# A kernel of 34 software-pipelined turns: the first two and the last one written out without the items that belong to no sequence

## The chip, the core and the metric

The kernel runs on one core of a Trainium2 chip, with its engines TensorE (PE, with its weight loads PEld), VectorE (DVE), ScalarE (ACT), GpSimd (POOL) and SyncE (SP, which issues the DMAs). The metric is the device time of one execution in microseconds. 2% of it, 136 us, is about what counts as a change below.

## What is computed

32 sequences of 512 tokens with 256 channels go through two layers, each attention and then a feed-forward part, all with layer norm before and a residual behind. All is float32.

```python
x = L0_attn_x                                   # (32, 512, 256)
x = x + _L0_attn_ref(_layernorm(x), ...)        # causal, 16 heads of 16, low-rank q/k/v with gelu and rope
x = x + _L0_ffn_ref(_layernorm(x), ...)         # router, top 2 of 8; 4 experts of 256 -> 128 -> 256; conv of 4 taps
x = x + _L1_attn_ref(_layernorm(x), ...)        # plain attention, 16 heads of 16
x = x + _L1_ffn_ref(_layernorm(x), ...)         # gelu(x @ input_patterns.T), mean over tokens, three top-k stages
```

The last part gives one row of 256 for each sequence, which is added to all its tokens. Only its first product (512 tokens by 2048 patterns, Gelu, sum over tokens) is done for each sequence; the rest is done for all 32 at once, at the end.

## The kernel before

After a preparation (weights are split in a high and a low part) one loop of TURNS = B + BEHIND - 1 = 34 turns runs on each of the five engines (`Fori(0, TURNS)`). The loop is a software pipeline over sequences: in turn b, the entry of sequence b (load, norm 0, compressed q/k/v, rope, the scores of the first half of the heads) stands beside layer 0's attention and feed-forward part of sequence b - 1, layer 1's attention of sequence b - 2, and the last projection, norm 3, the store and the pattern products ("fills") of sequence b - 3.

TABLE lists the 273 items of a turn in one order, which all engines follow: `s` are scores for the row maxima (TensorE writes, VectorE reduces), `t` the scores in the other direction (TensorE writes, ScalarE takes the exponential), `pv` the weighted sum of values, `h` and `n` the copy and normalisation of heads, `m` the row maxima turned (copied by ScalarE, stored by SP into q_stack), `y` and `o` the output projection, `stats`, `var`, `xh`, `turn` a layer norm and the transposition of its result, `c`, `qc`, `kc`, `qr`, `qs`, `kr`, `ks`, `v`, `qk` the projections, `split` the split of q or k before its store, `load` the reading back of q and k from DRAM by 12 DMAs, `g`, `u`, `hid`, `down` the experts, `router` and `route` the routing, `taps` and `conv` the convolution, `relu` and `simple` the two simple experts, `fills` the pattern products. Digits are layer, half of the heads, and place in it; t00000 is the first item of TensorE in a turn.

Behind the @ stands the PSUM bank of the item's result. Seven banks make a ring. Before TensorE writes a bank, wait_free (line 466) has it wait until the reader of the last use of that bank (before, line 222) is done. Readers count themselves in ring_read_act and ring_read_dve, TensorE counts what it has written in ring_filled. All other orders are semaphores too, each with a fixed number of steps in a turn (Signal, line 235), so a wait in turn b is for b times that number plus a place.

In turns 0, 1 and 2 the items of the sequences before the first one, and in turn 33 those behind the last one, run as well, on zeros, on sequence numbers taken modulo 32 or on what lies in memory; their results are overwritten or never read. Behind the loop a block without loop (line 1237) finishes sequence 31, and build_patterns makes the last part.

## Time and profile before

| | |
|---|---|
| time, median of 2 runs | 6820.05 us (6816.12 to 6823.98) |
| the profiled execution | 6834.54 us, span 6832.7 us |
| TensorE busy | 6087.8 us, 89%, 41361 matmuls |
| VectorE busy | 4984.2 us, 73% |
| ScalarE busy | 3299.2 us, 48% |
| POOL busy | 1132.2 us, 17% |
| DMA | 514.21 MB, 75 GB/s |

The loop lasts from 39.5 us to 6301.3 us of the span. Behind it come the last steps of sequence 31 and from about 6360 us the top-k stages and the final sum. The profile is of one execution, which took 14.5 us longer than the median.

### The profile page before, as it was taken

The page shows a single profiled execution, that of the slowest core. Times are in us where ns is not written, and L with a number is a line of the kernel's source. Part 1 is how long each engine was busy: PE and PEld are TensorE (multiplying, and loading weights), DVE is VectorE, ACT ScalarE, POOL GpSimd, SP SyncE. Part 2 cuts the span into 40 slices and gives each one's busy share as a digit, 9 for nine tenths or more (in the row PEclk, how much of TensorE's full clock was granted, in tenths as well). Part 3 has the DMA queues.
Part 4 walks back from the last instruction along what each step waited for, and adds up shares of the span by engine and source line. Part 5 has one row for each costly group of instructions (what it writes and reads, how often), then busy time and mean ns, then how long its engine had stood idle before and what let it go on. Part 6 is the DMA issues. An engine that isn't in the chain of part 4 may idle for free. (4 is left out here: it accounts for less than half of the span.)

```text
span 6832.7 us, 126309 instructions
## 1 busy us (share of the span) xinstructions
PE 6087.8 (89%) x41361; PEld 3681.8 (54%) x41361; DVE 4984.2 (73%) x8724; ACT 3299.2 (48%) x5279; POOL 1132.2 (17%) x885
## 2 busy tenths in 40 slices
PE   7999999999999999999999999999999999999122
PEld 4555555555555555555555555555555555555001
DVE  6766777777777767777777777767776777777778
ACT  3545555555545545555555555545555555554000
POOL 2111111111111111111111111111111111111000
PEclk9998999999999989999999999999998999999555
DMA  4333332333333333333333333323333333332213
GB/s 116 79 73 73 76 70 59 71 73 79 70 79 74 75 73 79 73 77 69 65 70 72 76 78 70 79 70 79 79 73 73 77 69 70 66 71 69 107 37 123
DMA packets 288929, 514.21 MB, mean 75 GB/s; under 512 B 35856, under 2 KB 91664, under 8 KB 287632
## 3 DMA queue, kind: packets, MB, share of 16 engines
q1 hardware_dynamic: 288144, 504.43, 32.5%
q8 instruction: 409, 6.70, 0.4%
q14 instruction: 376, 3.08, 0.2%
HBM read 303.22 MB, written 196.61 MB: 73 GB/s over the span
## 5 line engine op out<-in xcount | busy, mean ns | idle before, releaser
L847 DVE TENSOR_REDUCE neg_max<-ring 128x2 f32<-128x1024 f32 (+3 forms) x2176 | 2161.0, 1020 | 929.9 <-PE ring L1094 616.5
L674 ACT ACTIVATE probs<-ring 128x1024 f32<-128x1024 f32 (+3 forms) x2176 | 1808.3, 865 | 1198.9 <-PE ring L1062 620.7
L1109 PE MATMUL ring<-q_stack,k_stack 50*128 50x512 f32 (+3 forms) x4352 | 957.3, 448 | 227.9 <-issue 143.3
L1028 PE MATMUL o_bank<-probs,values 128*32 128x512 f32 (+3 forms) x8712 | 1037.3, 559 | 15.2 <-ACT probs L674 12.8
L1051 PE MATMUL ring<-xt,wf 128*128 128x512 f32 x2240 | 1022.5, 600 | 0.7 <-ACT xt L1269 0.7
L1094 PE MATMUL ring<-k_stack,q_stack 48*128 48x512 f32 (+3 forms) x4352 | 891.5, 433 | 84.2 <-DMA k_stack<-qk_dram 37.0
L1109 PEld LDWEIGHTS ring<-q_stack,k_stack 50*128 50x128 f32 x4352 | 418.3, 194 | 774.9 <-issue 378.4
L626 POOL TENSOR_TENSOR rstd<-var_eps,half_neg 128x4 f32<-128x4 f32 x136 | 138.3, 1017 | 4033.9 <-DVE var_eps L902 4033.9
L1094 PEld LDWEIGHTS ring<-k_stack,q_stack 48*128 48x128 f32 x4352 | 401.6, 189 | 631.7 <-issue 199.5
L706 ACT ACTIVATE ring<-ring 128x512 f32<-128x512 f32 x544 | 316.6, 582 | 820.1 <-PE ring L1051 820.1
L1051 PEld LDWEIGHTS ring<-xt,wf 128*128 128x128 f32 x2240 | 414.8, 190 | 465.2 <-issue 403.0
L1012 PE MATMUL ring<-xt_hi,wh 128*128 128x512 f32 x1224 | 524.9, 429 | 0.0
L1012 PE MATMUL ring<-xt_lo,wh 128*128 128x512 f32 x1224 | 483.4, 395 | 0.0
L1012 PE MATMUL ring<-xt_hi,wl 128*128 128x512 f32 x1224 | 483.2, 395 | 0.0
L1062 PEld LDWEIGHTS ring<-mask_k,shifted 64*128 64x128 f32 x4352 | 420.3, 211 | 19.5
L1062 PE MATMUL ring<-mask_k,shifted 64*128 64x64 f32 (+1 forms) x4352 | 411.7, 271 | 0.0
L1062 PEld LDWEIGHTS ring<-mask_q,shifted 64*128 64x128 f32 x4352 | 382.4, 192 | 16.2
L642 POOL TENSOR_TENSOR full<-full,cols 128x512 f32<-128x512 f32 (+3 forms) x340 | 370.4, 1089 | 26.6
L1062 PE MATMUL ring<-mask_q,shifted 64*128 64x128 f32 (+1 forms) x4352 | 352.6, 241 | 0.0
L1486 PE MATMUL ps<-ident,chosen 32*128 32x32 f32 x40 | 4.8, 290 | 362.8 <-DVE chosen L1421 314.3
L1028 PEld LDWEIGHTS o_bank<-probs,values 128*32 128x32 f32 x8712 | 185.6, 111 | 258.8 <-issue 170.6
L1012 PEld LDWEIGHTS ring<-xt_hi,wh 128*128 128x128 f32 x1224 | 223.1, 182 | 150.9 <-issue 37.0
(192 smaller groups left out, 8868.5 us busy)
## 6 DMA issues: line engine op xcount, KB each, us to landing
qk_dram<-qk SPq DMA_DIRECT2D x272, 512.0 KB, 3.3
q_stack<-qk_dram SPq DMA_DIRECT2D x816, 128.0 KB, 4.1
k_stack<-qk_dram SPq DMA_DIRECT2D x816, 128.0 KB, 6.2
out<-x_in SPq DMA_DIRECT2D x35, 512.0 KB, 2.9
res_dram<-xr SPq DMA_DIRECT2D x34, 512.0 KB, 9.0
x_in<-in_x SPq DMA_DIRECT2D x34, 512.0 KB, 5.0
xr<-in_x SPq DMA_DIRECT2D x34, 512.0 KB, 4.3
x_in<-res_dram SPq DMA_DIRECT2D x34, 512.0 KB, 3.2
```

Of the source, the lines that this page charges most:

```text
L626: nc.gpsimd.tensor_tensor(rstd[:, :], var_eps[:, :], half_neg[:, :], ALU.pow)\
L642: nc.gpsimd.tensor_tensor(out_, in0, in1, how).then_inc(conv_step.sem, 1)
L674: nc.scalar.activation(probs[:, u % 2, 2 * jp:2 * jp + 2, q0:S], pair(use)[:, :, q0:S], ACT.Exp, scale=SCALE).then_inc(freed(use), 1)
L706: nc.scalar.activation(bank(use), bank(use), ACT.Gelu, accum_out=acts_sum[:, use[1], bass.ds(b, 1)]).then_inc(freed(use), 1)
L847: nc.vector.tensor_reduce(neg_max[:, hf, g, qt, :, at], pair(use)[:, :, 0:keys], AX.X, ALU.max, negate=True).then_inc(freed(use), 1)
L1012: last = nc.tensor.matmul(dst, l, r, start=n == 0, stop=n == len(terms) - 1)
L1028: last = nc.tensor.matmul(o_bank[32 * j:32 * j + 32, q0:S], values[:, layer, kt, h * VW:h * VW + 32], probs[:, u % 2, j, q0:S], start=kt = ...
L1051: last = nc.tensor.matmul(dst, wf[:, cc, n * P:(n + 1) * P], xt3[:, cc, :], start=cc == 0, stop=cc == CC - 1)
L1062: last = nc.tensor.matmul(banks[:, side, c:c + n], lhs, mask[r, a:a + n], start=False, stop=n_part == 1)
L1094: last = nc.tensor.matmul(pair(use)[:, side, 0:keys], q_stack[r, hf, pr, qt * P:(qt + 1) * P], k_stack[r, hf, pr, 0:keys], start=True, sto ...
L1109: last = nc.tensor.matmul(pair(use)[:, side, q0:S], k_stack[r, hf, pr, kt * P:(kt + 1) * P], q_stack[r, hf, pr, q0:S], start=True, stop=la ...
L1486: last = nc.tensor.transpose(ps[:, 4, k * B:(k + 1) * B], chosen[:, k * P:(k + 1) * P], ident[0:B, 0:B])
```

## The change

FIRST = 2 turns ahead of the loop and LAST = 1 turn behind it are written out for each engine, and the loop runs over the 31 turns between. In a turn that is written out b is a number, and an item is left out where `lives` says that its sequence is none of the 32. In its place the engine owes the semaphore steps that the item would have made; before its next item that stays, `settle` waits until those semaphores stand at the value that the order demands, and adds all steps owed at once. Before it does, TensorE also waits for the banks of the items passed, as if it had written them, and the readers wait until TensorE has passed the last one of theirs. `before` now looks over items that are left out. In the loop nothing changes, and turn 2, which holds items of no sequence as well, stays in it.

```diff
 BEHIND = 3
+FIRST, LAST = 2, 1
 TURNS = B + BEHIND - 1
...
+ITEM = {u: i for i in ORDER for u in uses_of(i)}
...
+EARLIEST = {0: ("x_load", "c", "low_c", "qc", "kc", "qr", "qs", "kr", "ks", "turned", "split"),
+            1: ("xr_load", "logits", "router", "route", "g", "u", "hid", "down", "conv", "taps", "relu", "simple"),
+            2: ("qk", "res", "res_load"), 3: ("out", "fills")}
+NORM_BEHIND = {0: 0, 1: 1, 2: 2, 3: 3}
...
+def behind(item):
+
+    kind, *i = item
+    for n, kinds in EARLIEST.items():
+        if kind in kinds:
+            return n
+    if kind in ("stats", "var", "xh", "turn"):
+        return NORM_BEHIND[i[0]]
+    if kind == "bias":
+        return 1 + i[0]
+    if kind == "v":
+        return 2 * i[0]
+    if kind in ("y", "o"):
+        return 1 + 2 * i[0]
+    if kind in ("pv", "h", "n"):
+        return 1 + i[0] + (item in (("pv", 1, 1, 1, TT - 1), ("h", 1, 1, 1), ("n", 1, 1, 1)))
+    if kind == "t":
+        return 1 + i[0]
+    if kind in ("s", "load"):
+        return 2 if i[0] else i[1]
+    assert kind == "m"
+    return 2 if i[0] else int(i[1:] != [0, 0])
+
+
+def lives(b, item):
+
+    return not isinstance(b, int) or 0 <= b - behind(item) < B
+
...
-def before(use):
+def before(use, b):
 
     found = {}
     for k in banks_of(use):
         n = USE[use] - 1
-        while k not in banks_of(RING[n % len(RING)]):
+        while k not in banks_of(RING[n % len(RING)]) or n >= 0 and not lives(b, ITEM[RING[n]]):
             n -= 1
         last = RING[n % len(RING)]
...
-                turns = [before(use)[who] for use in uses if who in before(use)]
+                turns = [before(use, b)[who] for use in uses if who in before(use, b)]
...
+        def steps_of(who, item):
+
+            kind, *i = item
+            if who == "pe":
+                return {"filled": len(uses_of(item)), pv_done: int(kind == "pv")}
+            if who == "act":
+                return {ring_read["act"]: sum(reader_of(u) == "act" for u in read_at(item)),
+                        heads_made: int(kind == "h"), o_hi_made: int(kind == "y"),
+                        xt_hi_made: CC * int(kind == "turn" and i[0] != 3), rope_gelu: int(kind == "turned"),
+                        tanh_made: int(kind == "g"), hidden_hi: int(kind == "hid"),
+                        relu_made: int(item == ("relu", TT - 1)), qk_hi_made: int(kind == "qk")}
+            if who == "dve":
...
+            if who == "pool":
+                return {rstd_made: int(kind == "var"), biased: int(kind == "bias"),
+                        conv_step: conv_step.per * int(kind == "taps"), simple_added: int(kind == "simple")}
...
+        class Course:
+
+
+
+            def __init__(self, eng, who, b):
+                self.eng, self.who, self.b = eng, who, b
+                self.made = {qk_hi_made: 4} if who == "dve" else {}
+                self.owed = {}
+                self.passed = []
+
+            def settle(self):
+
+                if self.passed:
+                    if self.who == "pe":
+                        wait_free(self.eng, self.b, *self.passed)
+                    else:
+                        wait_full(self.eng, self.b, self.passed[-1])
+                self.passed = []
+                for sig, n in self.owed.items():
+                    at = self.made.get(sig, 0)
+                    if sig == "filled":
+                        self.eng.wait_ge(ring_filled, (self.b + 1) * len(RING) + at)
+                        self.eng.sem_inc(ring_filled, n)
+                    else:
+                        self.eng.wait_ge(sig.sem, sig.after(self.b, at))
+                        self.eng.sem_inc(sig.sem, n * sig.step)
+                    self.made[sig] = at + n
+                self.owed = {}
+
+            def skips(self, item):
+
+                if not isinstance(self.b, int):
+                    return False
+                steps = {sig: n for sig, n in steps_of(self.who, item).items() if n}
+                if lives(self.b, item):
+                    self.settle()
+                    for sig, n in steps.items():
+                        self.made[sig] = self.made.get(sig, 0) + n
+                    return False
+                for sig, n in steps.items():
+                    self.owed[sig] = self.owed.get(sig, 0) + n
+                if self.who == "pe":
+                    self.passed += uses_of(item)
+                elif self.who in READ_BY:
+                    self.passed += [u for u in read_at(item) if reader_of(u) == self.who]
+                    emitted[self.who] += steps.get(ring_read[self.who], 0)
+                return True
...
+        def run(eng, turn):
+
+            for b in range(FIRST):
+                turn(b)
+            with eng.Fori(FIRST, TURNS - LAST) as b:
+                turn(b)
+            for b in range(TURNS - LAST, TURNS):
+                turn(b)
...
         @block.sync
         def _(sp):
-            with sp.Fori(0, TURNS) as b:
+            def turn(b):
...
-                for here, (kind, *i) in enumerate(ORDER):
+                course = Course(sp, "sp", b)
+                for here, item in enumerate(ORDER):
+                    kind, *i = item
+                    if course.skips(item):
+                        continue
                     if kind == "qk":
...
+                course.settle()
+
+            run(sp, turn)
...
```

The other engines' blocks change as SP's does. SP's rows at the start of the pipeline, before: the loop begins with load01, the reading back of q and k into q_stack and k_stack (q_stored and k_stored count their stores).

```order
L464 ISA [waits ring_filled]
L564 DMA q_stack<-qk_dram 16x4x512 [waits q_stored]
L564 DMA q_stack<-qk_dram 16x4x512 x5
L571 DMA k_stack<-qk_dram 16x4x512 [waits k_stored]
L571 DMA k_stack<-qk_dram 16x4x512 x5
L464 ISA
L579 DMA q_stack<-max_rows_sb 2x2x512 [waits ring_read_act]
L579 DMA q_stack<-max_rows_sb 2x2x512
L464 ISA
L584 ISA [waits ring_read_dve]
L584 DMA out<-x_in 128x4x256
```

And with the change, in turn 0, which is now a stretch of its own:

```order
L723 DMA x_in<-in_x 128x4x256 [waits stacked1,max_rows,x_stored,q_stored,k_stored,stacked0,res_stored,xh_made]
L662 DMA qk_dram<-qk 128x2x512 [waits xr_loaded,res_loaded,stacked1,max_rows,qk_lo_made]
L662 DMA qk_dram<-qk 128x2x512 [waits qk_lo_made] x3
L692 DMA q_stack<-qk_dram 16x4x512 [waits max_rows,ring_filled,q_stored]
L692 DMA q_stack<-qk_dram 16x4x512 x5
L699 DMA k_stack<-qk_dram 16x4x512 [waits k_stored]
L699 DMA k_stack<-qk_dram 16x4x512 x5
L707 DMA q_stack<-max_rows_sb 2x2x512 [waits max_rows,ring_read_act]
L707 DMA q_stack<-max_rows_sb 2x2x512
```

The load of x, which stood behind two rounds of loads, six stores and the DMAs of three `m` before, is the first DMA, then come the four stores of the splits and load00.

TensorE's rows in the last third of turn 33: before, between two exponential items (L1109) of layer 1 stand a score item (L1094) and the router's product (L1012) of another sequence:

```order
L1094 MATMUL ring<-k_stack,q_stack 128x512 [waits ring_read_dve]
L1094 MATMUL ring<-k_stack,q_stack 128x512
L464 REGISTER_ALU
L1109 MATMUL ring<-q_stack,k_stack 128x512 [waits ring_read_act]
L1109 MATMUL ring<-q_stack,k_stack 128x512
L464 REGISTER_ALU
L1012 MATMUL ring<-xt_hi,wh 8x512 [waits ring_read_dve]
L1012 MATMUL ring<-xt_lo,wh 8x512
L1012 MATMUL ring<-xt_hi,wl 8x512
L1012 MATMUL ring<-xt_hi,wh 8x512
L1012 MATMUL ring<-xt_lo,wh 8x512
L1012 MATMUL ring<-xt_hi,wl 8x512
```

And with the change, at the same place (L1250 is a score item, L1265 an exponential one, L1188 the transposition of heads):

```order
L1250 MATMUL ring<-k_stack,q_stack 128x512 [waits ring_read_act]
L1250 MATMUL ring<-k_stack,q_stack 128x512
L1265 MATMUL ring<-q_stack,k_stack 128x512 [waits ring_read_act]
L1265 MATMUL ring<-q_stack,k_stack 128x512
L1188 MATMUL ring<-ident,heads 128x128 [waits ring_filled,ring_read_act,ring_read_dve,heads_made]
L1188 MATMUL ring<-ident,heads 128x128 x3
L1265 MATMUL ring<-q_stack,k_stack 128x512 [waits ring_read_dve,ring_filled,ring_read_act]
L1265 MATMUL ring<-q_stack,k_stack 128x512
L1265 MATMUL ring<-q_stack,k_stack 128x512 [waits ring_read_dve,ring_read_act]
L1265 MATMUL ring<-q_stack,k_stack 128x512
```

The products between are gone, and the first matmul behind each place waits for ring_filled and the readers besides.

## Rows read from the trace of the kernel before

**Rows 1.** The page: its head, and the granted TensorE clock in 40 slices.

```profile
span 6832.7 us, 126309 instructions
...
PEclk9998999999999989999999999999998999999555
```

**Rows 2.** Turns 0, 1, 33: length; busy PE, PEld, DVE, ACT, POOL; PEclk, DMA.

```profile
39.50:221.10 181.60, 173.24 (x1206) 105.22 (x1206) 134.15 (x247) 97.44 (x155) 32.48 (x25) 0.99 0.38 79
221.10:401.80 180.70, 172.92 (x1206) 105.21 (x1206) 133.92 (x247) 96.26 (x154) 32.48 (x25) 0.97 0.33 74
...
6123.50:6301.30 177.80, 173.88 (x1206) 105.81 (x1206) 132.08 (x245) 95.05 (x153) 32.50 (x25) 0.97 0.32 72
```

**Rows 3.** The same view for four stages of turn 1 and three of turn 33.

```profile
221.10:235.50 14.40, 14.32 (x108) 9.32 (x108) 6.50 (x21) 7.31 (x11) 3.39 (x2) 0.71 0.37 60
235.50:284.00 48.50, 47.03 (x470) 34.13 (x468) 39.67 (x79) 25.25 (x41) 4.36 (x3) 1.00 0.48 132
284.00:343.00 59.00, 57.99 (x249) 30.03 (x247) 43.70 (x65) 26.11 (x52) 1.02 (x1) 1.00 0.27 64
343.00:397.90 54.90, 53.58 (x386) 31.73 (x384) 42.00 (x82) 36.25 (x50) 23.70 (x19) 1.00 0.24 32
...
6123.50:6170.30 46.80, 46.34 (x414) 33.82 (x414) 30.77 (x70) 22.11 (x34) 4.43 (x3) 0.88 0.46 99
6170.30:6231.20 60.90, 59.95 (x310) 32.02 (x312) 44.97 (x67) 25.51 (x56) 3.34 (x2) 1.00 0.33 89
6231.20:6301.30 70.10, 67.58 (x484) 39.98 (x484) 56.35 (x110) 47.44 (x64) 24.73 (x20) 1.00 0.20 40
```

**Rows 4.** DMAs by line, median us to landing; load10 of turn 33, then s1000.

```profile
k_stack<-qk_dram SPq DMA_DIRECT2D x816, 128.0 KB, 6.2
...
x_in<-in_x SPq DMA_DIRECT2D x34, 512.0 KB, 5.0
...
6157.67 3.64 SPq L564 DMA_DIRECT2D q_stack<-qk_dram  x6
6161.35 2.77 SPq L571 DMA_DIRECT2D k_stack<-qk_dram  x6
...
6170.47 0.50 PE L1094 MATMUL ring<-k_stack,q_stack 48*128 48x512 f32 x2 [0.21 <-ACT probs L674]
```

**Rows 5.** Groups of instructions, shapes apart: count, busy us, mean ns, idle before.

```profile
L626 POOL TENSOR_TENSOR rstd<-var_eps,half_neg 128x4 f32<-128x4 f32 x136 | 138.3, 1017 | 4033.9 <-DVE var_eps L902 4033.9
...
L761 DVE BATCH_NORM_STATS2 stats<-x_in 128x6 f32<-128x256 f32 x272 | 98.6, 415 | 2.3
...
L939 DVE TENSOR_TENSOR qk<-full,qk 128x512 fp32r<-128x512 f32 x136 | 94.1, 692 | 4.6
```

**Rows 6.** The same view; then one item of fills on the timeline (start, length).

```profile
L847 DVE TENSOR_REDUCE neg_max<-ring 128x2 f32<-128x1024 f32 x1360 | 1628.7, 1221 | 809.6 <-PE ring L1094 616.5 <-PE ring L1062 188.9
L674 ACT ACTIVATE probs<-ring 128x1024 f32<-128x1024 f32 x1360 | 1345.8, 1026 | 807.4 <-PE ring L1109 543.0 <-PE ring L1062 258.6
...
6227.41 3.70 PE L1051 MATMUL ring<-xt,wf 128*128 128x512 f32 x8
```

**Rows 7.** Timeline: first matmuls of turn 32, a wait in turn 2; window after it.

```profile
5941.72 0.79 PE L1109 MATMUL ring<-q_stack,k_stack 50*128 50x512 f32 x2 [4.59 <-issue]
...
449.46 0.50 PE L1094 MATMUL ring<-k_stack,q_stack 48*128 48x512 f32 x2 [1.90 <-DMA k_stack<-qk_dram]
...
450.00:460.00 10.00, 9.95 (x76) 6.88 (x72) 6.71 (x14) 4.71 (x8) 1.88 (x2) 0.56 0.54 192
```

**Rows 8.** Timeline of TensorE: two matmuls that follow each other in one product.

```profile
6224.13 0.39 PE L1012 MATMUL ring<-xt_hi,wh 128*128 128x512 f32 x1
...
6224.36 0.39 PE L1012 MATMUL ring<-xt_lo,wh 128*128 128x512 f32 x1
```

**Rows 9.** DMA queues that bring instructions: packets, MB, share of 16 engines.

```profile
q8 instruction: 409, 6.70, 0.4%
q14 instruction: 376, 3.08, 0.2%
```

More of the change, by code:

```diff
@@ L615, in _, with turn @@
         def _(pool):
-            with pool.Fori(0, TURNS) as b:
+            def turn(b):
                 def add_bias(at):
@@ L754, in _, with turn @@
                             .then_inc(qk_hi_made.sem, 1)
+                course.settle()
+            run(act, turn)
         @block.vector
         def _(dve):
-            with dve.Fori(0, TURNS) as b:
+            def turn(b):
                 def take_stats(src, ts):
@@ L1223, in _ @@
                         channels(item, W_QK1 + k * E + hf * P, 2 * E)
+                course.settle()
+            run(pe, turn)
         layers.close()
```

37 lines of the change are left out of this document (34 added, 3 removed).

## The prediction

> **What bounds the kernel now.** I read the page's slices first: TensorE's granted clock is at or just under full speed as long as the loop runs, and half in the tail [rows 1]. Then I cut the loop into its 34 turns, which are easy to find because TensorE stands idle before each. Turn 0 takes 181.6 us, turn 1 180.7 us and turn 33 177.8 us, together 540.1 us. In turn 1 TensorE is busy 172.9 us, VectorE 133.9 and ScalarE 96.3 [rows 2]. The early turns cost as much as any other, though most of their items work on memory that holds no sequence. Inside a turn TensorE is full in every stage [rows 3], so a turn now ends when TensorE's list ends. The question is what ends a turn when most of that list is gone.
>
> **What the change removes.** By the rule of EARLIEST, turn 0 keeps 39 of 273 items (156 of 1206 matmuls), turn 1 keeps 150 (758 matmuls) and turn 33 keeps 123 (448 matmuls, with all eight fills). I laid the items of a turn over its 1206 matmuls [rows 2] and added, for the items that stay, the distance from an item's first matmul to the next item's. TensorE's work so measured is 20 us in turn 0, 85 in turn 1 and 88 in turn 33. The same on VectorE gives 31, 84 and 60 us; on ScalarE 5, 44 and 56 us. If TensorE's list still ended the turns they would shrink to 31 (VectorE's), 85 and 88 us and the kernel would win 540 - 204 = 336 us. That is a floor nobody reaches: what stays is one long chain of dependences whose gaps the removed items filled. So I follow the chain.
>
> **Turn 0** is one chain. x arrives 5.0 us after its issue [rows 4]. Then come four statistics of 0.42, the root on POOL 1.0 [rows 5], four normalisations of the same size and small steps: about 6 us. Turning and splitting x, the first product, its Gelu with a table load and the split of its result: about 8. Ten VectorE steps of about 0.7 [rows 5] and eight of about 0.4 for rope, splits and values take 10 at best. Here the new waits bite: qr, qs, kr, ks and v00 each follow skipped items, and before the next one TensorE waits for the reader of the last one's bank, so a product (six matmuls 0.23 apart, 1.4 [rows 8]) and its reader (0.7 to 1.4) alternate instead of overlapping: 20 rather than 10, and some 5 more at half clock. Then load00: its 12 issues took 6.5 us in turn 33, and the last landing costs 6.2 [rows 4]: 13. Then 15 score items, read by VectorE in 0.42 to 1.22 us each, the largest in [rows 6]: about 14 with TensorE one or two ahead. Sum 5 + 6 + 8 + 25 + 13 + 14 = 71, less some 4 for steps that overlap: **67 us**.
>
> **Turn 1** by the four stages of [rows 3]. To the first score item of the second half: 14.4 us before; it hangs on load01, 6.5 + 6.2 us [rows 4], so 13. To item c: 48.5 us before, of which 30 us of TensorE stay; exponentials and pv wait for each other, one fifth more, and one visit to the low clock: 39. From c to turn1: 59.0 before. What stays is serial (c, Gelu, qc, kc, rope, n011, y, o, root, xh1): 29 us step by step, 34 with the new waits and the clock. From turn1 to the end: VectorE is busy 42.0 us of 54.9 there before [rows 3] and nearly all of it stays (routing, experts, 15 score items), with the relu, POOL, VectorE tail at its end: 54. Sum **140 us**.
>
> **Turn 33** by the three stages of [rows 3]. Up to the first s1000: 46.8 before. In the trace the q loads start at 6157.67, the k loads at 6161.35, and s1000 runs at 6170.47, 12.8 us after the first [rows 4]. Those loads wait for qk01, which can come some 6 us earlier: 41. Scores and fills: 60.9 before. 27 score items of 1.22 us on VectorE [rows 6] are 33 us; eight fills of 3.7 us [rows 6] and the scores' own 0.35 are 39 on TensorE, and during a fill at most three score pairs lie ready in PSUM, so neither covers the other wholly: 49, and 5 for the clock: 54. Exponentials to the end: 70.1 before. 32 of 1.03 us on ScalarE [rows 6] with six small copies of about 0.6 are 37; the first wait on the last scores, 3; last pv and start, 3; eleven places where TensorE must first see the exponential just issued being read, 5; clock, 5: 53. Sum **148 us**.
>
> **Edges.** Turns 0 and 1 no longer jump back. Before such a turn TensorE is idle for 4.59 us [rows 7]. That is already in my turns; the entry into the loop is new and costs between 0 and those 4.59: I take 2. Leaving the loop replaces one jump: nothing.
> The Trainium skill (Advanced Engine Details and Errata, Control Flow Timing) gives about 51 ns for an unconditional branch and 108 ns for a compare-and-branch. By that the entry would cost nothing and the sum would be 2 us lower; the trace does not agree with it as the price of a jump back, since its row shows 4.59 us.
>
> **Sum.** Before 540.1; after 67 + 140 + 148 + 2 = 357; won 183 us. The profiled execution took 6834.5 us (span 6832.7), so 6651.5; the median of the runs is 14.5 lower than the profiled one: **6637 us**. The loop's other 31 turns and the tail are instruction for instruction the same. The new semaphore steps cost nothing of their own: they stand where an engine waits anyway, and what they cost by their waits is in the turns (17 us in all: 10 in turn 0, 2 in turn 1, 5 in turn 33). DMAs that are gone were no one's wait, so their removal is priced at nothing; they shorten the landings a little.
>
> **Rivals.**
> *The clock holds.* Without my clock terms (5 in turn 0, 11 in turn 1, 15 in turn 33) and with half of those waits, the three turns take 357 - 31 - 9 = 317 us: 6820 - 223 = 6597. For it: the loop runs at full clock for 170 us on end. Chance 0.15.
> *The clock falls and stays down.* After each jump the clock is low (0.71 over the first 14.4 us of turn 1 [rows 3]), and a wait of only 1.90 us for k_stack was followed by a window at 0.56 [rows 7]. So gaps far smaller than those of the short turns cost speed, and a pair of matmuls then takes 0.79 instead of 0.50 us [rows 7]. If half of TensorE's 85 and 88 us run at 1.2 GHz and two thirds of the extra lie on the path, 58 us take the place of the 26 of clock in turns 1 and 33: 357 - 26 + 58 = 389, won 151, 6669. If all of it runs slow and all is on the path, 173 us do: 504, and 6784. I give 0.2 to the first and 0.04 to the second, which is within 2%. The Trainium skill (TensorE: Matmul & The Clock Gate, Part 1) says that the low clock is the engine's default state and that its own work releases it; by that rule sparse turns are what must not be made, and the trace agrees in kind.
> *The turns hang on their chains and do not shrink.* If turns 1 and 33 keep their length because each stage's end is set by transfers and readers that stay, only turn 0 wins, 115 us: 6705. Against it: in [rows 3] no stage has VectorE or ScalarE busy over 82%. Chance 0.04.
> *Slower, by instruction fetch.* Code outside of the loop has to be brought in once more. The two instruction queues moved 409 + 376 packets in the span [rows 9], about 23 a turn; the straight turns hold about 1.1 turns of work, some 26 packets. If each cost a stop of 4.59 us, 119 us come back: 6756. At over 7.0 us (183 / 26) the change would lose, and at 11.2 us each (a landing of k_stack and one of x, one after the other [rows 4]) it would end at 6928. Against it: 9.8 MB for 126309 instructions [rows 1, 9] is 77 bytes for each one executed, so the loop's body is fetched in every turn already, and inside of a turn no such stops stand: TensorE is busy all but 3.9 of turn 1's 176.8 us up to its last item [rows 3]. Chance 0.02 for slower, 0.01 for 6756.
> *It does not do what it says* (the engines walk in lockstep through skipped items, so a turn is as long as before) is the third of these with turn 0 too: under 0.01.
>
> **How the numbers follow.** My forecast has 0.53; with the two neighbours on its sides it makes 0.88, all faster by over 2%. 2% is 136 us, about what a measurement of this kernel can tell from no change: 6684. Faster also has part of the spread of the low clock case; the rest, with the two cases within 2%, gives 0.07, and slower 0.02. Range 6595 to 6690: from the case that the clock holds to past the one with half the matmuls slow.
>
> **What would show it.** The loop's first t00000 (the first exponential item of turn 2) should start near 39.5 + 67 + 142 = 249 us of the span, where turn 1 ended at 401.8 before [rows 2]. Turn 0's last part should hang on load00's landing. Granted clock: well under 0.9 in turns 0, 1 and 33, and as before in between. VectorE should be near full in the score stage of turn 33 outside of fills, ScalarE near full in its last third. Wrong if turn 0 is over 90 us (the chain or the waits cost more), if turn 1 or 33 is over 165 (clock or lockstep), if SP or TensorE stand idle in the straight turns with no semaphore to name (fetch), or if the loop's turns change their mean.

## The result, and the profile after

The changed kernel takes 6626.1 us (median of 2 runs, 6617.4 and 6634.8) against 6820.05: ratio 0.971, 95% interval 0.968 to 0.975, 194 us less. Predicted were 6637, with a range of 6595 to 6690. The profiled execution took 6617.4 us (span 6615.6), 217.1 us less than the profiled one of before. The sum came out, by luck: two of its parts did not, and they cancelled.

The page after: its head, the granted clock in 40 slices, the instruction queues (packets, MB, share), against [rows 1, 9].

```profile
span 6615.6 us, 119326 instructions
...
PEclk8899999999999999999999999999999999998555
...
q8 instruction: 385, 6.31, 0.4%
q14 instruction: 201, 1.65, 0.1%
```

Windows of the changed kernel: turn 0, turn 1, the loop (turns 2 to 32), turn 33, the tail. Columns as in [rows 2]: length; busy PE, PEld, DVE, ACT, POOL; granted clock, DMA share, GB/s.

```profile
40.06:114.45 74.39, 32.20 (x157) 24.27 (x158) 28.73 (x55) 7.56 (x10) 1.02 (x1) 0.78 0.27 59
114.45:264.88 150.43, 109.46 (x763) 80.00 (x762) 80.08 (x156) 44.89 (x72) 27.80 (x22) 0.78 0.21 43
264.88:5929.65 5664.77, 5387.62 (x37393) 3273.13 (x37390) 4189.63 (x7627) 2983.49 (x4774) 1003.57 (x775) 0.97 0.35 74
5929.65:6088.38 158.73, 111.67 (x449) 48.02 (x450) 58.30 (x92) 55.30 (x84) 4.39 (x3) 0.80 0.21 44
6088.38:6615.60 527.22, 127.19 (x357) 55.70 (x357) 397.57 (x311) 21.77 (x43) 8.34 (x3) 0.58 0.23 88
```

The loop's turns 2 to 32, before:

```profile
401.85:6123.47 5721.62, 5439.04 (x37386) 3306.76 (x37387) 4165.33 (x7626) 2988.35 (x4774) 1006.28 (x775) 0.96 0.34 73
```

Turns 0 and 1 went from 362.3 to 224.8 us, 137.5 won. Turn 33, up to the tail's first matmul, went from 180.1 to 158.7, 21.4 won. The loop, in which no instruction changed, went from 5721.6 to 5664.8, 56.8 won; the tail won 1.9, the start lost 0.5. So the three turns won 159 us where 183 were forecast, and the loop gave 57 that nobody had asked for. Some 4 of these 57 are no change of the loop's turns: TensorE was idle for 4.12 us ahead of turn 33 before, and for 0.24 now that this turn is not reached by a jump back, and the window of the loop ends where turn 33 begins. In the rest it is the same matmuls (37386 and 37393 recorded) with 51 us less of busy time: the clock was higher.

Stages of turn 1 (four) and of turn 33 (three), cut at the same items as [rows 3]:

```profile
114.45:128.68 14.23, 12.25 (x81) 7.26 (x80) 2.54 (x4) 6.63 (x9) 0.00 (x0) 0.50 0.78 104
128.68:173.53 44.85, 37.14 (x370) 26.39 (x371) 19.96 (x42) 21.17 (x34) 3.34 (x2) 0.84 0.08 26
173.53:206.00 32.47, 18.06 (x93) 13.78 (x93) 16.87 (x38) 5.91 (x9) 1.02 (x1) 0.92 0.17 65
206.00:264.88 58.88, 42.01 (x221) 32.57 (x222) 40.72 (x73) 11.18 (x22) 23.44 (x19) 0.72 0.20 28
5929.65:5968.66 39.01, 18.06 (x101) 14.16 (x101) 17.17 (x46) 5.63 (x9) 4.39 (x3) 0.88 0.47 92
5968.66:6026.66 58.00, 47.60 (x130) 20.10 (x132) 31.48 (x32) 13.51 (x35) 0.00 (x0) 0.82 0.25 57
6026.66:6088.38 61.72, 46.00 (x221) 13.77 (x218) 9.65 (x14) 36.16 (x41) 0.00 (x0) 0.73 0.01 1
```

And the longest waits of TensorE in the short turns (start, length, instruction, idle before it and who ended it):

```profile
50.86 0.87 PE L1311 MATMUL ring<-ident,xh 128*128 128x128 f32 x3 [9.74 <-DVE xh L1062]
...
94.64 0.47 PE L1250 MATMUL ring<-k_stack,q_stack 48*128 48x128 f32 x2 [17.41 <-DMA k_stack<-qk_dram]
...
233.24 0.79 PE L1165 MATMUL ring<-xt_hi,wh 128*128 128x512 f32 x1 [7.97 <-DVE moe L1122]
...
5968.66 0.79 PE L1250 MATMUL ring<-k_stack,q_stack 48*128 48x512 f32 x2 [7.79 <-DMA k_stack<-qk_dram]
```

The edges: the loop is entered without any gap (the first t00000 of the loop follows the last score item at once), while every jump back still leaves TensorE idle for 3.9 to 4.6 us.

```profile
264.45 0.45 PE L1250 MATMUL ring<-k_stack,q_stack 48*128 48x384 f32 x2 [0.98 <-DVE neg_max L996]
264.74 0.31 PE L1215 MATMUL ring<-mask_q,shifted 64*128 64x128 f32 x4
264.88 0.48 PE L1265 MATMUL ring<-q_stack,k_stack 50*128 50x512 f32 x2
```

### The profile page after: what moved, and what is told of

Same layout as the page of the kernel before. It is cut to its first block and busy times, and to the rows that moved or that the text cites. A ratio compares the mean times of both kernels' runs of the same rounds, so it can differ in the third digit from the quotient of the medians.

```text
span 6615.6 us, 119326 instructions
## 1 busy us (share of the span) xinstructions
PE 5768.1 (87%) x39105; PEld 3481.2 (53%) x39105; DVE 4773.3 (72%) x8288; ACT 3113.0 (47%) x4982; POOL 1065.3 (16%) x836
## 5 line engine op out<-in xcount | busy, mean ns | idle before, releaser
L996 DVE TENSOR_REDUCE neg_max<-ring 128x2 f32<-128x1024 f32 (+3 forms) x2064 | 2045.6, 1018 | 890.5 <-PE ring L1250 554.5
L816 ACT ACTIVATE probs<-ring 128x1024 f32<-128x1024 f32 (+3 forms) x2048 | 1702.4, 865 | 1136.3 <-PE ring L1215 591.3
L1265 PE MATMUL ring<-q_stack,k_stack 50*128 50x512 f32 (+3 forms) x4096 | 897.7, 447 | 187.3 <-issue 131.5
L1181 PE MATMUL o_bank<-probs,values 128*32 128x512 f32 (+3 forms) x8200 | 970.7, 556 | 15.4 <-ACT probs L816 12.9
L1250 PE MATMUL ring<-k_stack,q_stack 48*128 48x512 f32 (+3 forms) x4128 | 845.6, 433 | 152.3 <-DMA k_stack<-qk_dram 48.5
L1204 PE MATMUL ring<-xt,wf 128*128 128x512 f32 x2112 | 966.0, 601 | 3.0 <-DVE neg_max L996 1.8
L1265 PEld LDWEIGHTS ring<-q_stack,k_stack 50*128 50x128 f32 x4096 | 390.9, 192 | 708.0 <-issue 314.5
L1250 PEld LDWEIGHTS ring<-k_stack,q_stack 48*128 48x128 f32 x4128 | 382.0, 190 | 660.4 <-issue 174.0
L1165 PE MATMUL ring<-xt_hi,wh 128*128 128x512 f32 (+1 forms) x1162 | 500.6, 431 | 27.5 <-DVE moe L1122 9.7
L1165 PE MATMUL ring<-xt_hi,wl 128*128 128x512 f32 (+1 forms) x1162 | 461.1, 397 | 0.0
L1165 PE MATMUL ring<-xt_lo,wh 128*128 128x512 f32 (+1 forms) x1162 | 461.0, 397 | 0.0
L1165 PEld LDWEIGHTS ring<-xt_hi,wh 128*128 128x128 f32 (+1 forms) x1162 | 212.9, 183 | 174.0 <-issue 39.9
```

Source lines behind the costliest of these rows:

```text
L816: nc.scalar.activation(probs[:, u % 2, 2 * jp:2 * jp + 2, q0:S], pair(use)[:, :, q0:S], ACT.Exp, scale=SCALE).then_inc(freed(use), 1)
L996: nc.vector.tensor_reduce(neg_max[:, hf, g, qt, :, at], pair(use)[:, :, 0:keys], AX.X, ALU.max, negate=True).then_inc(freed(use), 1)
L1165: last = nc.tensor.matmul(dst, l, r, start=n == 0, stop=n == len(terms) - 1)
L1181: last = nc.tensor.matmul(o_bank[32 * j:32 * j + 32, q0:S], values[:, layer, kt, h * VW:h * VW + 32], probs[:, u % 2, j, q0:S], start=kt = ...
L1204: last = nc.tensor.matmul(dst, wf[:, cc, n * P:(n + 1) * P], xt3[:, cc, :], start=cc == 0, stop=cc == CC - 1)
L1250: last = nc.tensor.matmul(pair(use)[:, side, 0:keys], q_stack[r, hf, pr, qt * P:(qt + 1) * P], k_stack[r, hf, pr, 0:keys], start=True, sto ...
```

## Where the loop's 57 us came from

In the loop before, some turns take 187 to 195 us and most 180 to 183. Setting the items of a long turn against those of a usual one, the difference begins at s1000, the first score item of layer 1, which waits for load10. One such place, on TensorE's timeline of the kernel before, and the 24 us behind it:

```profile
2488.74 0.60 PE L1094 MATMUL ring<-k_stack,q_stack 48*128 48x512 f32 x2 [1.44 <-DMA k_stack<-qk_dram]
```

```profile
2488.50:2512.50 24.00, 23.70 (x144) 14.58 (x146) 13.55 (x25) 9.36 (x15) 3.33 (x2) 0.51 0.33 115
```

The granted clock is 0.51 for 24 us, at TensorE's full load. Before has 8 such stretches behind s1000 in turns 1 to 32, after 1 in turns 2 to 32. A turn with one averages 191 us, one without 182 to 183.

Why fewer? Load10 itself is issued faster. SP's queue, load10 in a turn before, then after (six q loads, six k loads; start, length):

```profile
1189.40 4.07 SPq L564 DMA_DIRECT2D q_stack<-qk_dram  x6
1193.52 2.77 SPq L571 DMA_DIRECT2D k_stack<-qk_dram  x6
```

```profile
1208.71 2.68 SPq L692 DMA_DIRECT2D q_stack<-qk_dram  x6
1211.44 2.77 SPq L699 DMA_DIRECT2D k_stack<-qk_dram  x6
```

Before, the third of the six q loads takes 1.81 us instead of 0.43. It does so, with 0.9 us or more, in 26 of 33 turns, and in 27 of 33 an instruction packet of 16 KB starts within half a microsecond of it. After, it takes 0.43 us in every turn, and the packet starts 4 to 9 us later, mostly about 6, when the twelve issues are over or nearly so. In this turn of before the queue view of the 1.81 us has one packet of queue q8:

```profile
q8 instruction: 1, 0.02, 4.5%
```

The first theory (P) was therefore: leaving code out of the loop's surroundings shifted where the loop's instruction packets fall in a turn, this shortened load10, and so TensorE's wait at s1000, and so the stretches at half clock. Its rivals: (V) the number of stretches is chance, another draw in each execution; (S) the short turns themselves let the loop start in a better phase. In what follows a stretch is a stretch at half clock that begins at s1000's wait or just behind it; where turn 1 is written out, a stretch in turn 2 is counted only where it is said.

## The experiments

All ratios are to the kernel before on the same chip. That kernel took 6847 to 6873 us there, not 6820, so ratios are compared, and lengths of turns where they are from profiles of one chip.

**The two kernels again.** No edit.

> The kernel before, once more, to see whether its loop behaves in another execution as in the profiled one. There a 16 KB instruction packet falls on the third DMA of load10 in nearly every turn (1.81 instead of 0.43 us), load10's twelve issues take 5.7 to 7.1 us, and about ten of turns 2 to 32 show a stretch at half clock behind s1000 and take 187 to 195 instead of 182 us. Theory P (place of the instruction packets, fixed by how the code lies): the same again, mean turn 184 to 185 us, load10 6 to 7 us, 7 or more long turns. Theory V (chance of the execution): load10 5.1 us in many turns, and a mean turn anywhere between 182 and 185. Either way a ratio of 1.00 within 0.4%.

> The changed kernel, once more. Theory P: load10's twelve issues take 5.1 us in every turn of the loop, the mean turn is 182.5 to 183.2 us, at most three turns have a stretch at half clock behind s1000; ratio 0.971 +- 0.003. Theory V: the mean turn comes out between 182 and 185 us, load10's issues differ from those of the first profile, and the ratio lies between 0.968 and 0.98. In both the three short turns take 383 +- 5 us together.

Before again: ratio 0.998 (0.994 to 1.003), mean loop turn 185.6 us, load10 6.9 us from its first issue to the end of its last (after: 5.5), 10 stretches behind s1000; its ten runs spread from 6822 to 6911 us. After again: 0.968 (0.962 to 0.975), mean loop turn 183.5, load10 as short as in the first profile in every turn, 2 stretches. So the issue of load10 belongs to the kernel and not to the execution, and V's claim on it falls. But turn 1 took 160.4 us here, not 150.4, at 0.68 of the clock instead of 0.78; the three short turns took 397, outside the expected 383 +- 5.

```profile
40.07:117.46 77.39, 35.67 (x157) 26.65 (x158) 28.75 (x55) 7.56 (x10) 1.02 (x1) 0.78 0.25 56
117.46:277.85 160.39, 123.84 (x763) 88.75 (x762) 79.58 (x156) 45.11 (x72) 27.77 (x22) 0.68 0.19 40
```

**One end at a time.** `FIRST, LAST = 2, 0` and `FIRST, LAST = 0, 1`.

> FIRST = 2, LAST = 0: only turns 0 and 1 are written out. They won 137 us in the profile (362.3 to 224.8 us). If turns do not influence each other, the start of turn 2 stands at 265 us as in the changed kernel, and turn 33 takes 180 us and jumps out of the loop. Theory P: the loop's gain comes or stays away with how the code lies, so load10 takes either 5.1 us (then 6820 - 137 - 55 = 6628) or 6.5 us (then 6683) in nearly every turn, and the number of long turns goes with it. Rival S (the loop gains because the short turns let it start in another phase): the gain is there too, 6628, whatever load10's issues take.

> FIRST = 0, LAST = 1: only turn 33 is written out; it won 21 us in the profile (180.1 to 158.7). Rival S: the loop starts as before, so it keeps its mean turn of 184.6 us and the time is 6820 - 21 = 6799. Theory P: either 6799 with load10 at 6.5 us, or 6744 with load10 at 5.1 us in every turn, since the code lies otherwise. Turn 33 159 +- 4 us in both.

FIRST alone: 0.974 (0.967 to 0.981), 6699 us. As a ratio that is between the two figures expected (6628 and 6683 of 6820, or 0.972 and 0.980). Load10 was short in every turn, yet 6 stretches behind s1000 stood in the profile, and the mean loop turn was 184.1. LAST alone: 0.988 (0.982 to 0.995), 6803 us, 70 less than before, of which turn 33 explains 22 (157.8 us). Load10 was long (as before), yet only 4 stretches came, and the mean loop turn was 184.0. So load10's issue alone does not decide a loop's time; and S is no help either, since LAST alone does not touch the loop's start. (Some 4 of LAST's other 48 us are the gap ahead of turn 33.)

**The code shifted, the loop untouched.** In the kernel before:

```diff
         def _(pe):
+            for _ in range(64):
+                nc.tensor.matmul(o_bank[:, 0:8], wh[:, 0:P], wh[:, 0:8], start=True, stop=True)
             with pe.Fori(0, TURNS) as b:
```

> The kernel before with 64 tiny matmuls (8 columns, a bank nobody reads) ahead of TensorE's loop: 128 instructions more in its code, some 5 us, and nothing changed in the loop. Theory P: the instruction packets fall at other places of a turn; if none falls on load10's issues they take 5.5 us to the end of the last instead of 6.8, the stretches at half clock behind s1000 go from 8 to 10 to 2 or 3, and the kernel is 25 to 50 us faster for all its extra work (ratio 0.993 to 0.997). If load10 keeps 6.8 us, as many stretches as before and a ratio of 1.001. Theory V (stretches by chance alone): anything between 0.995 and 1.005, with no tie to load10's issue.

This is the test of P's first step, and it holds. SP's queue in the loop of this kernel:

```profile
1221.82 2.67 SPq L564 DMA_DIRECT2D q_stack<-qk_dram  x6
1224.53 2.77 SPq L571 DMA_DIRECT2D k_stack<-qk_dram  x6
```

The 1.4 us are gone in every turn, a packet of 16 KB now starts some 3 us ahead of the third DMA and none within half a microsecond of it, and 2 stretches behind s1000 are left of 8 to 10, by nothing but 128 instructions on another engine. The time, though, is 0.999 (0.995 to 1.002), not the 0.993 to 0.997 expected: nine of its turns had the longest low clock behind the jump (17.1 or 20.5 us, below), against five and six before, and took 186 us. Mean loop turn 184.4.

**The wait at s1000 covered.** In every turn of the kernel before:

```diff
+                        wait_free(pe, b, use)
+                        for _ in range(8 if (layer, hf, pr, qt) == (1, 0, 0, 0) else 0):
+                            nc.tensor.matmul(pair(use)[:, 0, :], wh[:, 0:P], wh[:, 0:S], start=True, stop=True)
                         if (pr, qt) == (0, 0):
                             wait_for(pe, stacked[hf], b, 24 if hf == layer else 12)
-                        wait_free(pe, b, use)
```

> The kernel before, with 8 matmuls of no use (128x512, 0.22 us each) in every turn between the freeing of s1000's banks and its wait for load10, so that TensorE works for 1.8 us where it else stands for up to 2.2. If the stretches at half clock in the middle of a turn come from that wait: none of them, the mean turn 182.5 to 183.5 us instead of 184.6 and 185.7, ratio 0.990 to 0.994, although TensorE does 34 x 1.8 = 60 us of work that nobody needs. If they come from something else that only coincides with the wait: as many as before and 0 to 1 us more a turn, ratio 1.000 to 1.006.

Not one stretch behind s1000 is left: the wait is their cause. On the timeline the eight matmuls, and s1000 behind them without a wait:

```profile
1184.83 2.11 PE L1091 MATMUL ring<-wh 128*128 128x512 f32 x8
1186.87 0.50 PE L1096 MATMUL ring<-k_stack,q_stack 48*128 48x512 f32 x2
```

Ratio 0.997 (0.995 to 0.999), less than the 0.990 to 0.994 expected: a loop of 5703.5 us (mean 184.0) with 31 times 2.1 us of useless work in it, much of which did not fit into the wait.

Over nine profiles of kernels with this same loop body (before and after twice each, and five others), TensorE waited less than 1.3 us at s1000 in 179 turns, and 1 had a stretch at half clock behind it; 1.3 to 1.6 us in 45 turns, 14 stretches; 1.6 to 1.9 in 38, 20; 1.9 and more in 11, 9. Load10 long: 22 stretches in 95 turns; load10 short: 22 in 178. The 1.4 us on the issue arrive only in part: the wait at s1000 is 1.2 us in the mean where load10 is long and 0.9 us where it is short.

**The straight code with nothing left out.** `lives` returns True; turns 0, 1 and 33 are whole.

> Turns 0, 1 and 33 are written out but nothing is left out of them, so the code is 1.1 to 2.9 turns longer to fetch and three jumps fewer are taken. Prediction's view (fetch of straight code costs nothing, the jumps cost their gap): no gap of TensorE at the starts of turns 1, 2 and 33 and at the tail, turns 0, 1 and 33 take 176 to 178 us instead of 180.1 to 181.6, ratio 0.997 to 0.999. With the clock at full speed at those starts up to 3 us more a turn: ratio 0.996. Rival (fetch): stops of TensorE with no semaphore to name inside the straight turns, and a ratio above 1.00. That the straight turns themselves calm the loop (rival S): mean loop turn 182.7 instead of 184 to 185.6 us and a ratio of 0.990.

```profile
39.40:391.70 352.30, 343.24 (x2414) 208.81 (x2414) 269.51 (x491) 191.81 (x307) 64.58 (x50) 1.00 0.37 77
391.70:6166.50 5774.80, 5454.83 (x37394) 3318.65 (x37394) 4198.85 (x7627) 2948.51 (x4743) 1003.28 (x775) 0.95 0.35 73
6166.50:6345.00 178.50, 171.24 (x1212) 103.37 (x1211) 135.35 (x248) 96.06 (x154) 32.34 (x25) 0.99 0.36 74
```

A turn written out takes 176.2 us with the clock at 1.00, and TensorE stands idle nowhere in it without a semaphore to name: the fetch rival is out for straight code. The ratio is 1.002 (0.998 to 1.006) all the same, because the loop behind it took 5774.8 us, a mean turn of 186.3, the longest of all, with load10 short and two stretches behind s1000, one of them in its first turn. Two things made it long. 11 of its turns had the longest low clock behind the jump, 20.5 us. And TensorE stops a second time there, some 5 us behind the jump:

```profile
581.45 0.79 PE L1265 MATMUL ring<-q_stack,k_stack 50*128 50x512 f32 x2 [4.52 <-issue]
...
586.78 0.48 PE L1215 MATMUL ring<-mask_k,shifted 64*128 64x64 f32 x3 [1.63 <-issue]
```

Such a second stop, of 0.8 to 2.5 us and with no semaphore to name, stands behind 25 of the 30 jumps of this loop, 37 us in all, and behind none in the other kernels with a body of one turn. In the turns looked at an instruction packet of 16 KB ends some 1.5 us before TensorE goes on, as one does some 1.8 us before it goes on at the jump; that TensorE waits for it is not shown, only likely.

So there are two lotteries. Behind each jump back TensorE runs at half clock for 3.4 to 20.5 us. Over ten profiles, the mean length of turns with no other stretch: with 3.4 us of it 180.8 us (4 turns); 6.8, 181.3 (29 turns); 10.2, 182.2 (141 turns); 13.7, 183.1 (35); 17.1, 185.8 (23); 20.5, 186.1 (17). And behind s1000 it may fall once more. Ten loops of 31 equal turns lie near one line: 5459 us plus 0.54 us for each us at half clock (369 us of it after, 509 and 553 before, 543 with the straight code whole), each within 2 to 21 us of it. The farthest above it, by 21 us, is the straight code whole, the one with the second stops.

**What is shown:** the loop's time goes with its half clock. After has 141 us less of it than before, which makes 76 us by the line, where 57 were measured, 4 of them the gap ahead of turn 33. Most of these 141 us are the seven stretches behind s1000 that it has fewer, and seven at some 8 us each make 56, an estimate. They begin at the wait, since covering it takes them all away. The place of the code decides load10's issue. That a long issue raises the number of stretches rests on 22 in 95 turns against 22 in 178, which is weak evidence. The place of the code also decides whether there is a second stop.

**What stays open:** what else decides the loop's time. The medians hint that it is more than the draw of one execution. After won 209 us on the second chip, its three short turns 145 to 170 of them (the bounds are from the two profiles of before); of the 174 that FIRST alone won, 42 to 56 us belong to the loop, of LAST alone's 70 some 37 to 48, of the shifted code's 11 all, and the whole straight code lost 17 to 42 there, its second stops among them. But the runs of the kernel before spread over 90 us, and the interval of each of the first three ratios is some 45 us wide to either side, so most of these differences are hardly clear of noise. Load10's issue explains only a part of them. Also, that a packet of instructions slows a DMA's issue on SP is not shown; they coincide, and they vanish together.

**The clock in the short turns.** Useless matmuls where TensorE waits longest:

```diff
+WARM = {(0, ("turn", 0)): 30, (0, ("s", 0, 0, 0, 0)): 55, (1, ("o", 0, 0)): 8, (1, ("turn", 1)): 12, (1, ("u", 2)): 28,
+        (33, ("o", 1, 0)): 8, (33, ("s", 1, 0, 0, 0)): 28}
...
+                    for _ in range(WARM.get((b, item), 0) if isinstance(b, int) else 0):
+                        nc.tensor.matmul(o_bank[:, :], wh[:, 0:P], wh[:, 0:S], start=True, stop=True)
```

> The changed kernel with matmuls of no use (into a bank nobody reads) where TensorE waits longest in the short turns: 30 and 55 in turn 0, 8, 12 and 28 in turn 1, 8 and 28 in turn 33, 0.22 us each at full clock. If the half clock costs time on the path, as the prediction priced it (5, 11 and 15 us), turn 0 falls from 74.4 to 69 us, turn 1 by 3 to 5 and turn 33 by 3 to 5, together 10 to 15 us. If the chain of readers and transfers sets the length whatever the clock: no change, within 3 us. If the extra matmuls outlast the waits because they themselves run at half clock: 5 to 10 us longer. In the time of the whole that is 0.2%, so the turns of the profile decide.

```profile
39.78:115.92 76.14, 54.93 (x241) 41.78 (x243) 28.50 (x55) 7.56 (x10) 1.02 (x1) 0.79 0.26 57
97.70:115.92 18.22, 11.33 (x95) 9.51 (x96) 11.11 (x16) 0.59 (x1) 0.00 (x0) 0.67 0.03 7
115.92:274.29 158.37, 129.93 (x810) 94.03 (x810) 79.75 (x156) 45.10 (x72) 27.93 (x22) 0.74 0.20 40
5963.44:6124.32 160.88, 122.95 (x484) 57.79 (x485) 58.42 (x92) 55.28 (x84) 4.40 (x3) 0.79 0.21 43
```

Turn 0 76.1 (77.4 in after's second profile), turn 1 158.4 (160.4), turn 33 160.9 (159.5): no change beyond 2 us, ratio 0.976 (0.967 to 0.985). But the useless matmuls hardly raised the clock: half clock makes up 33 us of turn 0 in both, 83 us of turn 1 instead of 103, 68 of turn 33 instead of 64. So this run is a test only where the clock did rise. Turn 0's scores had 12 us of half clock and took 18.2 us, where after has 20 and takes 19.8: 0.2 us per us, so that all of it costs some 4 us there, an estimate. VectorE, 11.1 us busy in these 18.2, and the hand-over between the two set most of the pace. Ahead of the scores the clock costs nothing that can be seen: in the kernel with FIRST = 3 turn 0 had 48 us of half clock and took 76.9 us. In turn 1 the clock seems to count: in five profiles with the same code of turn 1 it took 150.4 us with 66 us of half clock, 160.1 to 161.9 with 99 to 109, and 166.7 with 123: some 0.3 us per us. That the clock is the cause of the length there, and not the other way round, is not shown.

**The new waits.** TensorE waits for the banks of passed items once, at the end of a turn:

```diff
-            def settle(self):
+            def settle(self, last=False):
...
-                if self.passed:
+                if self.passed and (last or self.who != "pe"):
...
-                self.passed = []
+                    self.passed = []
...
-                course.settle()
+                course.settle(last=True)
```

> The changed kernel, but TensorE waits for the banks of the items it passed once, at the end of a turn, and no longer ahead of each next item. (It is enough: the wait of the item itself already looks over the items left out.) The prediction put 10 us of such waits in turn 0, 2 in turn 1 and 5 in turn 33. If that is right: turn 0 falls from 74.4 to about 64, turn 1 from 150.4 to 148, turn 33 from 156.4 to 151, together 17 us. If TensorE's other new wait at these places holds it just as long (it must see its own last matmul finished before it adds the steps owed), or the readers' own chain does: under 4 us in all three.

```profile
39.72:108.29 68.57, 30.88 (x156) 23.57 (x158) 28.64 (x55) 7.56 (x10) 1.02 (x1) 0.73 0.29 63
108.29:270.21 161.92, 127.41 (x763) 90.19 (x761) 79.54 (x155) 45.86 (x72) 27.48 (x22) 0.66 0.21 41
270.21:6016.22 5746.01, 5458.04 (x37393) 3314.47 (x37389) 4193.03 (x7627) 2983.06 (x4773) 1003.82 (x776) 0.95 0.35 73
6016.22:6168.16 151.94, 109.93 (x449) 47.63 (x450) 58.28 (x92) 55.05 (x84) 4.40 (x3) 0.80 0.22 46
```

Turn 0 68.6 us (70.0 in the last experiment, which has the edit too) against 74.4 to 77.6 in five profiles with the waits: 4 to 9 won. Turn 33 151.9 (154.5) against 157.8 to 159.5 in five: 3 to 8 won. Turn 1 161.9: nothing. The waits, priced at 10, 2 and 5, were priced somewhat high. The time shows none of it, 0.976 (0.972 to 0.980): its loop drew 8 stretches behind s1000, one of them in turn 2, and took 5746 us.

**More turns written out, fewer jumps.** `FIRST, LAST = 3, 1`; then, on top of it, a body of two turns:

```diff
-            with eng.Fori(FIRST, TURNS - LAST) as b:
-                turn(b)
+            assert (TURNS - LAST - FIRST) % 2 == 0
+            with eng.Fori(0, (TURNS - LAST - FIRST) // 2) as pair_of:
+                turn(pair_of * 2 + FIRST)
+                turn(pair_of * 2 + FIRST + 1)
```

> FIRST = 3, LAST = 1: turn 2 is written out as well, without its store and its fills (29 us of TensorE). If a quarter of it comes back as waits and clock and one jump's 4.4 us goes: turn 2 about 158 us instead of 180 to 182, 23 us less than the changed kernel, ratio 0.966. If VectorE's list holds the turn: 170 us, ratio 0.968. The loop of 30 turns keeps a mean between 182.5 and 184.5 us, with the number of its stretches at half clock.

> FIRST = 3, LAST = 1, and the loop's body is two turns long (15 rounds of two turns instead of 30 of one), so half of the jumps are gone. In the runs so far a turn behind a jump takes 180 to 186 us by how long the clock stays at half speed after the jump (6.8 to 20.5 us), and turns written out in full take 176 each with no half clock. So a round should take 182.8 + 176.3 = 359 us, 15 x 6.5 = 97 us are won over the kernel with FIRST = 3: some 6540 us where the kernel before takes 6870, ratio 0.952 to 0.956. If code twice as long has to be fetched anew and stops the engines: a ratio at or over 0.966.

Turn 2 and the 30 turns of the loop, of the first of these, then of the pairs:

```profile
279.55:453.78 174.23, 153.90 (x1097) 97.56 (x1094) 128.19 (x227) 83.64 (x117) 31.42 (x24) 0.85 0.37 74
453.78:5963.01 5509.23, 5244.55 (x36181) 3185.93 (x36181) 4041.30 (x7381) 2850.99 (x4590) 972.75 (x750) 0.96 0.35 74
```

```profile
277.87:454.93 177.06, 155.55 (x1097) 98.97 (x1093) 128.53 (x227) 83.87 (x117) 31.36 (x24) 0.85 0.38 74
454.93:5850.99 5396.06, 5180.48 (x36180) 3149.04 (x36181) 4044.53 (x7381) 2847.66 (x4590) 971.56 (x750) 0.98 0.36 75
```

FIRST = 3: 0.971 (0.968 to 0.974), as the changed kernel. Turn 2 is 174 to 177 us long, neither 158 nor 170. A turn written out whole takes 176.2, so writing it out brought the gain, and leaving 29 us of TensorE's work out of it brought 0 to 2 more: its clock fell from 1.00 to 0.85. Part of that is the new waits: with the late waits of the next run turn 2 takes 168.3 us. With turn 32 written out too (`FIRST, LAST = 3, 2`) there is no result. The pairs: 6529 us, 0.953 (0.950 to 0.956), as expected; the loop is 113 us shorter for 15 jumps, 7.5 us each, and its half clock went from 427 to 232 us.

**Five turns a round, and the late waits.** The same with `FIRST, LAST, BODY = 3, 1, 5` and the edit of the new waits.

> The kernel of pairs with a body of five turns (6 rounds) and TensorE's late waits. From the two profiles of one chip, the loop of 30 turns took 5509 us with 29 jumps back and 5396 with 14: 7.5 us a jump, the half clock behind it included. Five jumps are left, so 9 x 7.5 = 68 us less; the late waits won 8 us in turn 0 (77 to 68.6), nothing in turn 1 and 7 us in turn 33 (157 to 150). Together 6529 - 83 = 6446 us where the kernel before takes 6847: ratio 0.940 to 0.944. If the jump's price is only its gap of 4 us and the rest of the pairs' gain came by chance: 6478, ratio 0.946. If code of five turns stops the engines by its fetch (a body of two turns did not): TensorE idle without a semaphore inside of turns, and a ratio of 0.953 or more.

Measured: 6475.9 us, 0.947 (0.942 to 0.952), the fastest of all; nearer to the rival's figure than to the first. Its 30 turns took 5354 us, 42 less than the pairs' for 9 jumps: 4.6 us each and not 7.5. A good part of the missing 26 us is a second stop behind each of its five jumps, of 1.2 to 3.7 us, 11 us in all; the pairs have none. (Five stretches at half clock fell inside of its turns, but the pairs have four as long.) Four rounds of it (20 turns, 178.7 us each), turn 33, and one of its jumps with the second stop behind it:

```profile
1321.72:4895.36 3573.64, 3438.71 (x24121) 2085.98 (x24122) 2696.96 (x4920) 1897.97 (x3060) 647.72 (x500) 0.98 0.36 76
5791.71:5946.21 154.50, 112.18 (x449) 48.59 (x449) 58.34 (x92) 55.24 (x84) 4.39 (x3) 0.78 0.21 45
```

```profile
3109.32 0.80 PE L1267 MATMUL ring<-q_stack,k_stack 50*128 50x512 f32 x2 [4.54 <-issue]
...
3114.58 1.91 PE L1183 MATMUL o_bank<-probs,values 128*32 128x512 f32 x2 [2.29 <-issue]
```

The Trainium skill (Runtime: NRT & Kernel Launch, Instruction fetch mechanics) says that instructions come in blocks of 16 KiB, read ahead in sequence, and that a taken branch out of the blocks at hand makes the engine wait for a fetch. The runs agree in kind: packets of 16 KB on one of the two instruction queues (8 KB on the other), no stop in the straight turns, about 4 us at each jump back. The same page calls the crossing of a block mostly hidden. The second stops of two kernels, 0.8 to 3.7 us each, may be crossings that are not, and so may the 1.4 us on a DMA's issue of the kernel before; both only coincide with packets.

## Why the prediction was right, and where it was not

**Turn 0, 67 predicted, 74.4 measured (77 in four later profiles).** Up to load00 the sum held: s0000 at 54.6 us of the turn (57 in later profiles), 53 by the sum. Inside it two sizes cancel. The chain up to TensorE's last product ran at full clock and ended 37 us into the turn, where the steps make 44 less the 4 of overlap, 5 of them for a half clock that was not there; the waits, priced at 10, cost 4 to 9. The wait for load00 was then 17.4 us and not 13. The mis-sized term is the 15 scores: 19.8 us and not 14. They were added as VectorE's durations with TensorE ahead; in fact VectorE was busy 11.4 of 19.8 us, and only some 4 of the rest are clock.

**Turn 1, 140 predicted, 150.4 measured.** Stages 14.2, 44.9, 32.5, 58.9 against 13, 39, 34, 54. Both misses are in the dense stages, where exponentials and pv, or experts and scores, wait for each other: the "one fifth more" was too little, and the clock stood at 0.84 and 0.72. The clock term, 11 us, is the one that looks mis-sized: at 0.3 us per us, 66 us of half clock make 20, an estimate from the five profiles, and in later executions 30 to 37. The waits, 2, cost nothing.

**Turn 33, 148 predicted, 158.7 measured.** Stages 39.0, 58.0, 61.7 against 41, 54, 53. s1000 came earlier, as worked out. The last stage failed: ScalarE was said to be near full, and was busy 36.2 of 61.7 us. Its 37 us of work were rightly summed; that the rest is 16 was not. TensorE was busy 46.0 us there at 0.73; that a pair of items at half clock and an exponential follow one another instead of overlapping would explain it, and is argued, not shown. The waits, priced at 5, cost 3 to 8. VectorE near full in the score stage outside of fills: 31.5 us busy beside 29.6 us of fills in 58.0, so neither shown nor refuted.

**The edges.** The entry was priced at 2 us and costs nothing (0 us idle). Leaving it was priced at nothing, and that was wrong by 4 us: TensorE was idle for 4.12 us ahead of turn 33 before, behind a jump back, and is for 0.24 us now. This gap lies in the loop's window.

**The loop.** "The loop's other 31 turns and the tail are instruction for instruction the same" was true, and that they take the same time did not follow. This step failed by 53 us, 57 with the gap ahead of turn 33, and it repaired the 24 us that the three turns lacked. That the time came out within 11 us of the forecast is luck. In the page's slices the clock was at 9 with some 8s; I read it as "at or just under full speed" and left it there. The row with a wait of 1.90 us and a window at 0.56 behind it [rows 7] was used for the short turns and never asked how often it stands in the loop: eight times, some 8 us each.

**The rivals.** The clock falls and stays down: half right. It was at half for 33 of 74 us in turn 0 and 66 of 150 in turn 1, and by the runs some 4 and 20 us of that lay on the path, both estimates. The clock holds: wrong. Turns do not shrink: right for turn 2 in the later runs, but for its jump and for the 8 us of the waits, wrong for 1 and 33. Fetch: wrong for straight code, and the packets fell from 785 to 586. Of the signs of "wrong if" the last came, the loop's mean turn; the others stayed away in this profile (with FIRST alone turn 1 took 166.7 us, over the 165). The loop's first t00000 stood at 264.9 us, not at 249.

## What to carry over

Follow the chain of what is left in a short turn, as here, but price a stage where two engines hand work to each other above the longer list's time: in the four densest stages here 40 to 67% more, where I took 29 to 43%. An untouched loop is not an unmoved one: look in the profile of before at how its turns differ among each other, since what varies there (here the clock, behind one wait and behind the jump) moves with any change of the code around it. And a loop's jump can be the dearest thing in it: making the body two turns long won 117 us, where leaving work out of a third turn won 0 to 2, and some 8 with the late waits. A longer body has a price of its own to look for: TensorE stopped a second time behind each jump of the body of five turns.

## What the runs showed of the hardware

- A jump back leaves TensorE idle for 3.3 to 5.0 us and at half clock for 3.4 to 23.9 us behind it, together 7.5 us each in the step from one to two turns a round. Entering a loop left no gap (0 us).
- Behind the jumps of two kernels, by no more than another place or length of the code, TensorE stopped a second time, some 5 us later: 0.8 to 2.5 us in 25 of 30 turns, 1.2 to 3.7 us behind each of five.
- A wait of 1.3 to 1.6 us of a TensorE that was busy before was followed by 14 to 24 us at half clock in 14 of 45 cases, 1.9 us and more in 9 of 11, and each such stretch cost about 8 us.
- A DMA's issue on SP took 1.4 us more in 26 of 33 turns of a loop, and in none of them with 64 tiny matmuls ahead of TensorE's loop.
- Runs of the kernel before spread over 90 us on one chip (6822 to 6911), in step with the mean granted clock (0.933 to 0.920).
